# Attention's outputs turned in 32x32 blocks by VectorE, and projection's bias added in an earlier stage

## The edit

In `attend` the two `lay` parts and `give_back` go from TensorE, and `raw` and `channels` from ScalarE. VectorE instead turns the weighed values within blocks of 32x32 (`first_heads` for the first two groups of heads, `normalise` for the third), divides by the sums, and turns the blocks back. `project` still has four matmuls, of other rows (`w_eight` of eight heads, `w_four` of four heads with zeros elsewhere), without a bias row, and stands at another quad. Projection's bias is added to `h` in `qkv`, stored as `h_bias`, and loaded in `attend` in place of the tokens and the text. `factor` loads the rows of `out_w` by head.

```diff
@@ qkv
+            def store_h(i, b):
+                g = 2 * i + b
+                sp.wait_ge(h_bias_done[b], i + 1)
+                sp.dma_start(scratch["h_bias"][g, 0:T0], h_bias[b][:, 0]).then_inc(h_bias_stored[b], 16)
+                sp.dma_start(scratch["h_bias"][g, T0:N], h_bias[b][0:T1, 1]).then_inc(h_bias_stored[b], 16)
-            staged(sp, B, (0, load), (3, store_v), (4, store_turned))
+            staged(sp, B, (0, load), (1, store_h), (3, store_v), (4, store_turned))
@@ qkv, VectorE
             def norm(i, b):
                 step = Tally(3 * (2 * i + b) + 2)
+                dve.wait_ge(out_bias_in, 16)
+                dve.wait_ge(h_bias_stored[b], 32 * i)
+                for t, rows in tiles:
+                    last = nc.vector.tensor_tensor(h_bias[b][0:rows, t, :], h[b][0:rows, t, :], out_bias[0:rows, :], ALU.add)
+                last.then_inc(h_bias_done[b], 1)
                 dve.wait_ge(std_done[b], i + 1)
@@ factor
-CONST_DMAS = 22
+CONST_DMAS = 36
+            for head in range(H):
+                chunk, of = divmod(HD * head, C)
+                of_head, row = io["out_w"][of:of + HD, chunk], QUAD * (head % 4)
+                if head < 8:
+                    to = row + HD * (head // 4)
+                    sp.dma_start(held["w_eight"][to:to + HD], of_head).then_inc(const_in, 16)
+                else:
+                    for t in range(2):
+                        to = row + HD * t
+                        sp.dma_start(held["w_four"][to:to + HD, t], of_head).then_inc(const_in, 16)
@@ attend, SyncE
             def load_h(i, b):
-                g = 2 * i + b
+                of = scratch["h_bias"][2 * i + b].rearrange("(t p) d -> p t d", t=2)
                 for lo, hi in even(0, HALF_N):
-                    sp.dma_start(h[b][lo:hi, 0, :], img[g, lo:hi]).then_inc(h_in[b], 16)
-                for lo, hi in even(0, NP - HALF_N):
-                    sp.dma_start(h[b][lo:hi, 1, :], img[g, HALF_N + lo:HALF_N + hi]).then_inc(h_in[b], 16)
-                sp.dma_start(h[b][NP - HALF_N:, 1, :], io["txt"][g]).then_inc(h_in[b], 16)
+                    sp.dma_start(h[b][lo:hi], of[lo:hi]).then_inc(h_in[b], 16)
@@ attend, TensorE
-            return view(base, [1, SLOTS], [ROWS_P, 2], [SLOTS, 2 * SUB])
+            return view(base, [1, SLOTS], [128, 2], [SLOTS, 2 * SUB])
                 else:
-                    pe.wait_ge(raw_done, 2 * g + 1)
+                    pe.wait_ge(by_block, 2 * g + 1)
-            def lay(i, b, t):
...
-            def give_back(i, b):
...
             def project(i, b):
                 g = 2 * i + b
                 pe.wait_ge(o_t_done, g + 1)
                 for t in range(2):
-                    for c in range(2):
-                        last = nc.tensor.matmul(out_ps[0:HALF_N, D * t:D * t + D],
-                                                o_t[0:C + 1 - c, c, ROWS_P * t:ROWS_P * t + HALF_N],
-                                                out_w[0:C + 1 - c, c, :], start=c == 0, stop=c == 1)
+                    out = out_ps[0:HALF_N, D * t:D * t + D]
+                    nc.tensor.matmul(out, o_t[:, 128 * t:128 * t + HALF_N], w_eight[:], start=True, stop=False)
+                    last = nc.tensor.matmul(out, o_t[:, 2 * 128:2 * 128 + HALF_N], w_four[:, t, :], start=False, stop=True)
                 last.then_inc(projected, 1)
             def image(i, b):
                 for q in range(NQ):
                     mix(i, b, q)
                     if exists(*quad(i, b, q, -1)[:2]):
                         turn(*quad(i, b, q, -1))
-                    if q < 4 and exists(*before(i, b, 2)):
-                        outputs(*before(i, b, 2), q + 2)
-                    if q >= 4 and exists(*before(i, b)):
-                        outputs(*before(i, b), q - 4)
+                    if q == 1 and exists(*before(i, b, 2)):
+                        project(*before(i, b, 2))
+                    if q == 4 and exists(*before(i, b)):
+                        weigh(*before(i, b), 0, 2)
+                    if q == 5 and exists(*before(i, b)):
+                        weigh(*before(i, b), 2, 3)
@@ attend, VectorE
-            def scales(i, b, t):
...
+            def first_heads(i, b):
+                dve.wait_ge(weighed, 2 * (2 * i + b) + 1)
+                nc.vector.transpose(o_q[:, 0:2].rearrange("p r q c -> p (r q c)"), out_ps[:, 0:4 * 128]).then_inc(by_block, 1)
+
+            def normalise(i, b):
+                g = 2 * i + b
+                dve.wait_ge(weighed, 2 * g + 2)
+                nc.vector.transpose(o_q[:, 2].rearrange("p q c -> p (q c)"), out_ps[:, 0:2 * 128]).then_inc(by_block, 1)
+                dve.wait_ge(by_block, 2 * g + 2)
+                nc.vector.reciprocal(o_inv[:], view(o_q[:, 0, 0, HD:], [QUAD, 6 * BLOCKS])).then_inc(inv_done, 1)
+                dve.wait_ge(inv_done, g + 1)
+                dve.wait_ge(o_t_done, g)
+                nc.vector.tensor_tensor(view(o_n[:], [HD, 2], [QUAD, 2 * BLOCKS], [1, HD]),
+                                        view(o_q[:, 0, 0, 0:], [2 * 128, 2], [QUAD, 2 * BLOCKS], [1, HD]),
+                                        view(o_inv[:], [2 * BLOCKS, 2], [1, 2 * BLOCKS], [0, HD]),
+                                        ALU.mult).then_inc(scaled, 1)
+                nc.vector.tensor_tensor(view(o_n[:, 2 * 128:], [HD, 2], [QUAD, BLOCKS], [1, HD]),
+                                        view(o_q[:, 2, 0, 0:], [128, 2], [QUAD, BLOCKS], [1, HD]),
+                                        view(o_inv[:, 4 * BLOCKS:], [BLOCKS, 2], [1, BLOCKS], [0, HD]),
+                                        ALU.mult).then_inc(scaled, 1)
+                dve.wait_ge(scaled, 2 * g + 2)
+                dve.wait_ge(projected, g)
+                nc.vector.transpose(o_t[:], o_n[:]).then_inc(o_t_done, 1)
             def image(i, b):
                 for q in range(NQ):
-                    if q in (1, 2) and exists(*before(i, b, 2)):
-                        scales(*before(i, b, 2), q - 1)
-                    if q == 4 and exists(*before(i, b, 2)):
+                    if q == 0 and exists(*before(i, b, 2)):
+                        normalise(*before(i, b, 2))
+                    if q == 3 and exists(*before(i, b, 2)):
                         residual(*before(i, b, 2))
+                    if q == 5 and exists(*before(i, b)):
+                        first_heads(*before(i, b))
                     lows(i, b, q)
```

More of the change, by code:

```diff
@@ L565, in qkv @@
         bias = sb("bias", [128, 3 * D])
+        out_bias = sb("out_bias", [128, D])
+        h_bias = two(sb, "h_bias", [128, 2, D])
         ident = sb("ident", [128, 128])
@@ L595, in qkv @@
             "top_stored", "v_stored", "gram_stored", "qk_t_stored"))
+        out_bias_in, h_bias_done, h_bias_stored = sem("out_bias_in"), two(sem, "h_bias_done"), two(sem, "h_bias_stored")
         block = ctx.enter_context(nc.Block())
@@ L616, in _ @@
             sp.dma_start(bias[:], bass.AP(row.tensor, row.offset, [[0, 128], [1, 3 * D]])).then_inc(bias_in, 16)
+            out_row = io["out_w"][C:C + 1, 0]
+            sp.dma_start(out_bias[:], bass.AP(out_row.tensor, out_row.offset, [[0, 128], [1, D]])).then_inc(out_bias_in, 16)
             def store_v(i, b):
@@ L635, in _ @@
                 sp.wait_ge(v_stored[b], 32 * B // 2)
+                sp.wait_ge(h_bias_stored[b], 32 * B // 2)
                 sp.wait_ge(qk_t_stored[b], 16 * B // 2)
@@ L812, in scratch_tensors @@
         "h2": dram("h2", (B * N, D)),
+        "h_bias": dram("h_bias", (B, N, D)),
     }
@@ L825 @@
 PER_GROUP = H // GROUPS
-CONST_DMAS = 22
+CONST_DMAS = 36
+BLOCKS = 4
 def attention_tiles(nc, ctx):
@@ L838, in attention_tiles @@
         "ident": sb("ident", 128, 128),
-        "out_w": sb("out_w", C + 1, 2, D),
+        "w_eight": sb("w_eight", 128, D),
+        "w_four": sb("w_four", 128, 2, D),
         "head_of": sb("head_of", C, HG),
@@ L852, in attention_tiles @@
         "prob": [two(f"prob{k}_", 128, 2, 256) for k in range(2)],
-        "o_inv": sb("o_inv", ROWS_P, 2, H),
-        "o_t": sb("o_t", C + 1, 2, NPAD),
     }
@@ L934, in _ @@
                 sp.dma_start(held[name][:], io[name]).then_inc(const_in, 16)
-            for lo, hi in ((0, C), (C, C + 1)):
-                sp.dma_start(held["out_w"][lo:hi], io["out_w"][lo:hi]).then_inc(const_in, 16)
-            sp.wait_ge(raw_zeroed, 4)
+            sp.wait_ge(raw_zeroed, 5)
+            for head in range(H):
[8 more added lines that the diff above has]
+                        sp.dma_start(held["w_four"][to:to + HD, t], of_head).then_inc(const_in, 16)
             for tile, name in ((held["mix_raw"], "mix"), (held["mix_scale"], "mix_scale"), (held["mix_here"], "mix_here")):
@@ L957, in _ @@
                 nc.gpsimd.memset(view(tile[:, 0, 0:], [S, H], [HD + 1, HD]), 1.0).then_inc(zeroed, 1)
-            for name in ("mix_raw", "mix_scale", "mix_here", "mix_w"):
+            for name in ("mix_raw", "mix_scale", "mix_here", "mix_w", "w_four"):
```

(42 more changed lines are left out.)

## What the kernel has to compute

```python
h = concatenate([tokens(x), txt], axis=1)              # 64 x 228 x 192
q, k, v = split(layernorm(h) @ qkv_w.T + qkv_b)        # 12 heads of 16
dots = einsum('bhnd,bhmd->bhnm', qr(q).Q, qr(k).Q)
attn_g = dots * dots * grassman_scale
mixed = einsum('oc,bcnm->bonm', conv_w, concatenate([attn_g, attn_g], 1)) + conv_b
out = einsum('bhnm,bhmd->bhnd', softmax(mixed), v)     # 64 x 12 x 228 x 16
h = h + out.reshape(64, 228, 192) @ proj_w.T + proj_b
h = h + ffn(layernorm(h))
```

## Where the time went without the edit

| | |
|---|---|
| time, median of 3 runs | 3022.05 us (3016.25 to 3023.18) |
| profiled execution: its time, its span | 3028.5 us, 3025.2 us |
| busy: TensorE matmul (PE), its weight loads (PEld) | 85%, 49% |
| busy: VectorE (DVE), ScalarE (ACT), GpSimd (POOL) | 77%, 63%, 40% |
| mean granted TensorE clock | 0.909 |

### Profiler output for the unedited kernel

How to read it: one execution, slowest core, us unless ns; L and a number is a source line. 1 busy time by engine, 2 the same in 40 slices (tenths; PEclk the granted TensorE clock), 3 DMA queues, 4 the chain that set the end, 5 groups by cost and what they waited for, 6 DMA issues and landing times. The chain is left out here.

```text
span 3025.2 us, 85961 instructions
## 1 busy us (share of the span) xinstructions
PE 2561.4 (85%) x28296; PEld 1475.3 (49%) x28296; DVE 2329.0 (77%) x4519; ACT 1892.2 (63%) x3844; POOL 1203.4 (40%) x2128
## 2 busy tenths in 40 slices
PE   7888888759999102999999999999999996877776
PEld 3444434336666001555555555555555553544454
DVE  7999999946666694777777777777777775888887
ACT  5656655513333001778888888888888873777776
POOL 0000000025555602767776777777677660000000
PEclk9888899879999555999999999999999997888898
DMA  2222222125544303777777777776777761122221
GB/s 71 63 64 64 66 64 62 59 81 138 138 137 133 87 0 88 165 170 171 176 175 170 170 179 170 171 180 171 170 177 174 170 163 41 59 70 71 80 75 63
DMA packets 323265, 355.14 MB, mean 117 GB/s; under 512 B 177610, under 2 KB 254507, under 8 KB 322956
## 3 DMA queue, kind: packets, MB, share of 16 engines
q0 software_dynamic: 138208, 181.82, 26.2%
q1 hardware_dynamic: 156252, 160.09, 18.5%
q10 hardware_dynamic: 28752, 12.56, 1.5%
HBM read 114.95 MB, written 70.39 MB: 61 GB/s over the span
## 5 line engine op out<-in xcount | busy, mean ns | idle before, releaser
L1251 POOL DMA_DIRECT2D d_by_query<-d_by_head x1536 | 888.2, 586 | 360.5 <-PE d_mix_ps L1312 297.4
L1492 DVE TENSOR_REDUCE d_low<-d_mix_ps 128x2 f32<-128x456 f32 x768 | 450.6, 627 | 340.4 <-PE d_mix_ps L1312 339.9
L1439 ACT ACTIVATE d_prob<-d_mix_ps,d_low 128x228 f32<-128x228 f32 x1536 | 565.8, 451 | 141.8 <-DVE d_low L1492 130.6
L1502 DVE COPY d_prob_t<-d_turn_ps 128x480 f32<-128x480 f32 x768 | 465.1, 647 | 2.2 <-PE d_turn_ps L1326 2.1
L1312 PE MATMUL d_mix_ps<-d_by_query,d_mix_w 64*64 64x456 f32 x3072 | 410.2, 570 | 9.3 <-DMA d_by_query<-d_by_head 7.1
L1431 ACT ACTIVATE d_by_head<-d_dots_ps 120x1368 f32<-120x1368 f32 x256 | 335.7, 1311 | 107.5 <-PE d_dots_ps L1297 107.2
L1703 PE MATMUL e_hid_ps<-e_part,e_w1q 96*128 96x384 bf16 x1368 | 291.4, 360 | 79.6 <-DVE e_part L1820 79.6
L1326 PEld LDWEIGHTS d_turn_ps<-d_ident,d_prob 60*128 60x128 f32 x6144 | 221.1, 138 | 279.0 <-issue 279.0
L1297 PE MATMUL d_dots_ps<-d_k_on,d_q_on 16*120 16x228 f32 x3072 | 272.8, 383 | 9.0 <-issue 5.8
L1326 PE MATMUL d_turn_ps<-d_ident,d_prob 60*128 60x60 f32 x6144 | 272.6, 229 | 2.0 <-issue 1.2
L650 POOL DMA_DIRECT2D s_gram<-b_gram x384 | 197.2, 514 | 177.2 <-DVE b_gram L796 130.3
(11 more groups left out here) (176 smaller groups left out, 4314.1 us busy)
## 6 DMA issues: line engine op xcount, KB each, us to landing
d_by_query<-d_by_head POOLq DMA_DIRECT2D x1536, 106.9 KB, 4.6
s_qk_t<-b_qk_t SPq DMA_DIRECT2D x64, 342.0 KB, 2.8
d_qk_t<-s_qk_t SPq DMA_DIRECT2D x64, 342.0 KB, 3.2
a_window<-windows SPq DMA_DIRECT2D x49, 306.0 KB, 2.8
a_patch_t<-patches_t SPq DMA_DIRECT2D x49, 256.0 KB, 2.9
e_h<-s_h SPq DMA_DIRECT2D x38, 288.0 KB, 3.5
e_h_again<-s_h SPq DMA_DIRECT2D x38, 288.0 KB, 2.9
out<-e_res POOLq DMA_DIRECT2D x38, 288.0 KB, 3.2
```

The lines of the kernel that those rows point to most:

```text
L1251: pool.dma_start(by_query[b][to:to + HG * (SUB - 1) + 1:HG], by_head[k][SLOTS * SUB * s:SLOTS * SUB * (s + 1), slot, :]).then_inc(relayed[ ...
L1439: last = nc.scalar.activation(prob[q % 2][s][:, c, 0:N], mix_ps[s][:, N * c:N * c + N], ACT.Exp, scale=-1.0, bias=low[q % 2][:, s, c:c + 1])
L1492: nc.vector.tensor_reduce(low[q % 2][:, s, :], mix_ps[s][:, 0:2 * N].rearrange("p (c n) -> p c n", c=2), AX_X, ALU.min).then_inc(lows_done, 1)
L1502: nc.vector.tensor_copy(prob_t[b][:, :, :, at:at + 4 * SUB], view(turn_ps[u][:], [4 * SUB * H, 2], [4 * SUB, H], [1, 4 * SUB]))\
```

## Forecast, written ahead of the run

The prediction took a TensorE busy throughout attention as the bound, with VectorE's later first minima eating part of its freed time: 3022 - 55 - 3 + 5, about 2968 us, between 2935 and 3010 us.

## On the chip

The edit cost 1.9% of the run time.

The changed kernel took 3084.84 us (median of 4 runs, 3080.84 to 3097.61) against 3022.61 us for the kernel before beside it: a ratio of 1.0194 (95% interval 1.0158 to 1.0229). The profiled execution took 3097.61 us with a span of 3095.9 us, 70.7 us longer than the span before.

The account below looks back on a forecast made before the run.

Parts of the forecast that it names:

- TensorE's removed work: Attention: two `lay` groups and `give_back` leave a full TensorE, 1.5 us an image; 96 us could go over 64 images.
- The price of the chain: Attention, VectorE: two turns, reciprocal and two multiplications, about 1.9 us, bring the first quad's minima about 0.75 us later.
- the first turn, of 512 columns: Attention, VectorE: takes 0.7 us and fits the idle microsecond before the last minima of an image.
- Projection: Attention, TensorE: keeps four matmuls, weighing its own; no time was put on it.
- The net of an ordinary image: Attention: of 1.5 us removed from TensorE some 0.85 us an image stays gained, 55 us over 64 images.
- The bias part: Stage that makes queries: two more stores on SyncE's queue may hold back the next load, 5 us added.
- The further loads of constants: Fourteen more loads, claimed to hide under the factorisation.
- The way to the other side: Attention: 32-bit turns cost three times a copy, chain grows by 1.7 us, 109 us come back: 3077 us; slower 0.10.
- the 3 us forecast for the end: Some 3 us to be saved at the end, beside the attention stage's gain over 64 images.

## Afterwards

### Why the prediction was wrong

The prediction gave 2968 us, 54 us less than before; the change took 3084.84 us, 62 us more.

**The main cause.** A quad of this attention is a loop across engines: TensorE mixes, VectorE takes minima, ScalarE the exponentials, and the next mix waits for these. The change put two of its three block turns, a reciprocal and two multiplications, 1.97 us together, in front of the first minima of each image. These came 0.70 us late, and TensorE waited 0.60 us ahead of the second mix (the 0.67 us that it also waits within that mix stay when this work is left out). With projection alone moved back to its old quad and the work in one piece the kernel took 3087.95 us; with the work also cut into three and spread over three quads, the same instructions took 3018.54 us, against 3084.84 us after the change. And a chain of 1.7 us of useless turns in the same place of the kernel before made that one slower by 25 us.

**An ordinary image, in three parts.** It grew from 20.45 to 20.88 us. Less work on TensorE took 0.48 us off: 19.97 us with projection in its old quad and VectorE's work cut into three. That work in one piece put 0.67 us on. Projection's move from the fourth quad to the second put 0.24 us on, with the chain whole (20.88 against 20.64 us) and with the turns left out against the chain cut up (20.21 against 19.97 us): with projection moved the fifth mix took 1.23 us, and 1.00 us with it in place. No run has both projection in place and the turns left out.

**Point by point.**

- *TensorE's removed work, 1.5 us an image.* The size was right, its worth was not, and this is the step that failed. The prediction took TensorE, busy all of the time, as the only bound, and let everything stay that the later first minima did not eat. With VectorE's turns left out altogether an image took 20.21 us against 20.45 us before: 0.24 us of the 1.5 us. The most that any run gained is 0.48 us, with VectorE's work cut into three and projection in its old quad. Most of the rest became waiting within mixes. With the turns left out the second, fourth and fifth mix take 1.67, 1.53 and 1.23 us, where a mix that nothing holds takes 0.99 us: 1.4 us of waiting an image, against 0.3 us before. From the start of the first mix to the end of the second it took 4.31 us in that run and 4.30 us in the kernel before, which has 0.48 us more of TensorE's work in between: there the loop across the engines sets the time, and the work between the two mixes only filled it. The profile of the kernel before had the sign: its second mix took 1.29 us instead of 0.99 us, so it waited there already, and yet TensorE counted as busy for 900 of 900 us. A wait inside a matmul group counts as busy.
- *The price of the chain.* Its length (1.9 us forecast, 1.97 us measured) and the delay of the first minima (0.75 and 0.70 us) were right, and so was that the first turn, of 512 columns, fits ahead of the last minima, which come 1.03 us after their mix before and after. What was wrong was to set the delay off against a gain of which two thirds didn't exist. Against the run without VectorE's turns the chain costs 20.88 - 20.21 = 0.67 us an image, all of it in the first quad (3.30 us instead of 2.64 us). There is also a slip in the sum: 1.5 less 0.75 us leaves 0.75 us, and the prediction wrote 0.85.
- *Projection.* That it keeps its own weight was right (1.49 us before and after). Its new quad was put at nothing and cost 0.24 us an ordinary image.
- *The net of an ordinary image.* Forecast 0.85 us shorter; measured 0.43 us longer, about 26 us over the 61 distances behind the first two.
- *The clock, which the prediction left out.* The new wait stands ahead of matmuls, and behind it the granted clock fell to 0.51 for some 3 us in 13 of the last 56 images: 13 x 1.6 = 21 us. In all three kernels with the whole chain (the change, the change with projection moved back, the change without its bias part) the falls between the first and the last images all stand in the second quad, behind this wait. In the three in which TensorE waited for as long within the second mix but not ahead of it (turns left out; chain cut into three; idle chain in the kernel before) there were none between the first and the last images. That this comes from a less dense TensorE is likely but only argued. At the start of the stage the clock also stayed at 0.50 longer, and five distances there took 20 us more. With VectorE's turns left out these five took 101.5 us, as before, which points to its new work; the version with the chain cut into three lost 18 us there as well, and the one with projection alone moved back only 5 us. Each is a single profile, and what of the change does it stays open.
- *The bias part.* Forecast 5 us, measured 9 us in the profile of the changed kernel and 15 to 18 us in three others that have the part: through the load of the next image behind two more stores in one queue, as forecast, since with the part undone the wait of the statistics for that load fell from 45.8 to 7.3 us in 200 us. The kernel then took 3079.08 us, 6 us less, which is within the noise. The further loads of constants hide, as forecast: with them kept and the bias part undone the factorisation ended at 1152.5 us, against 1153.2 us before.
- *The way to the other side.* The prediction named dearer turns as the way to a slower kernel, 3077 us. The time came close to that, but by another road: a turn of 512 columns took 0.72 us, of 256 columns 0.44 us and of 384 columns 0.58 us, near the 0.7, 0.35 and 0.5 us assumed.

**The sum in the trace.** 9 us in the stage that makes queries and the factorisation; in attention 26 us by the longer ordinary image, 21 us by falls of the clock, some 18 us more in its first images, and some 4 us at its end, of 68.6 us; and 7 us less in the rest, whose code is the same, which stays unexplained. At the end of attention the last mixes came some 8 us later, and what follows the last mix took 21.8 us instead of 25.4 us: the 3 us forecast for the end are there. That is the 70.7 us by which the profiled span grew; the profiled execution was the slowest of four, and the medians differ by 62 us.

### What to carry to other kernels

An engine that is busy all of the time in a stage need not bound it: look for operations that are longer than their usual length, since a wait inside a group counts as busy, and work out the loop across engines from one stage's start to its next. Work taken from such an engine was worth here only what the loop didn't fill, 0.48 us of 1.5 us. Work given to another engine cost, between two links of the loop, about what it had over the idle time there (0.67 us of a chain of 1.97 us, 0.37 us of one of 1.7 us), and little where it was cut to the idle time ahead of each link. Moving an operation that stays the same can cost too (0.24 us), when it leaves a quad in which it filled the wait. An addition off the critical path can still cost if it puts stores ahead of a load in the same queue.

### What the runs showed of the hardware

TensorE's clock fell although the engine waited in each image only 0.6 us ahead of a group and 0.67 us within it, and 872 us of 900 counted as busy: the turns and projection behind that wait ran at a granted clock of 0.51, a turn of 16 transposes took 1.08 us instead of 0.71 us, and an image grew from 20.88 to 22.46 us, in every third to sixth image. The Trainium skill ("TensorE: Matmul & The Clock Gate", Part 1: The HAM clock gate) has two states of that clock, 1.2 and 2.4 GHz, set by how busy the engine has lately been; this trace agrees as far as the two levels go, with 0.51 and 1.00.

VectorE turned 32-bit data in blocks of 32x32 at about the pace of a copy: 717 ns for 512 columns out of PSUM, beside 647 ns for a copy of 480 columns.
